# A two-layer gated transformer on one core: the first half's experts as dense units around the second half's sorted tiles

## The diff under test

Half 0 no longer has tiles. Its eight experts become dense units like those of the first layer, with four `up` chunks, and a `down` cut into four `part`s. The shared unit and six experts stand ahead of the 15 tiles of half 1, with the chain of half 1 between their pieces; the shared unit of half 1 and the last two experts stand behind them. All of We1 is loaded once for these units and split into high and low parts. The scatters are issued in four pairs, and pairs two to four wait for the `up` chunk before them. SyncE issues the fifteen We1 loads first and then the rows; TensorE reads each tile's expert number just before the tile. The output's second half is stored first. Beside this the second attention scales its queries and takes its exponentials straight out of PSUM.

```diff
-    units = expert_units(1, 0) + expert_units(1, 1) + expert_units(3, 0) + expert_units(3, 1)
+    AHEAD = 6
+    ahead_of_tiles = [(3, 0, E)] + [(3, 0, e) for e in range(AHEAD)]
+    behind_tiles = [(3, 1, E)] + [(3, 0, e) for e in range(AHEAD, E)]
+    units = expert_units(0) + expert_units(1) + ahead_of_tiles + behind_tiles
     unit_at = {unit: u for u, unit in enumerate(units)}
...
+    def parts_of(unit):
+        return [("part", *unit, i) for i in range(HB)]
+
+    def add_second_units(mine, between, last):
+
+        rest = list(between)
+
+        def some():
+            if rest:
+                schedule.extend(rest.pop(0))
+
+        for unit in mine:
+            schedule.extend(("up", *unit, c) for c in range(0, HC1 // 2))
+            if last is not None and last[0] == 1:
+                schedule.append(("down", *last))
+                last = None
+            some()
+            schedule.extend(("up", *unit, c) for c in range(HC1 // 2, HC1))
+            some()
+            if last is not None:
+                schedule.extend(parts_of(last)[0:HB // 2])
+                some()
+                schedule.extend(parts_of(last)[HB // 2:])
+                schedule.append(("down", *last))
+                some()
+            last = unit
+        schedule.extend(parts_of(last))
+        schedule.append(("down", *last))
         return rest
...
+    into_ff1 = with_gaps(norm_items(3, 0) + [("xbias", 3, 0), ("r1", 0), ("logits", 3, 0), ("top", 3, 0)], ("xhat",))
+    splits = [("split", "we1", i) for i in range(E + 1)]
+    rest = add_units(expert_units(0)[n_tail:], one_by_one(
         [("stats", 1, 1), ("xhat", 1, 1), ("k1", 0), ("xT", 1, 1), ("logits", 1, 1), ("top", 1, 1), ("v1", 0),
          ("hot", 1, 1), ("weights", 1, 1), ("k1", 1), ("v1", 1), ("wT", 1, 1), ("b2", 1, 1)]))
-    attend1 = {p: with_gaps(norm_items(2, p) + [("q1", p), ("s1", p), ("pT1", p), ("o1", p)], ("xhat", "s1"))
-               for p in range(2)}
-    into_ff1 = {p: with_gaps(norm_items(3, p) + [("xbias", 3, p), ("r1", p), ("logits", 3, p), ("top", 3, p)],
-                             ("xhat",)) for p in range(2)}
-    chain = [[]] + attend1[0] + into_ff1[0]
+    chain = [[]] + attend1[0] + into_ff1
     chain = [(rest[k] if k < len(rest) else []) + items for k, items in enumerate(chain)]
-    chain[2] = [("split", "we1", 0)] + chain[2]
+    chain = [splits[k:k + 1] + items for k, items in enumerate(chain)]
     chain[0] = [("consts",)] + chain[0]
-    rest = add_units(expert_units(1, 1), chain)
-    first, second = expert_units(3, 0)[0], expert_units(3, 1)[0]
-    schedule.append(("down", *units[unit_at[first] - 1]))
+    rest = add_units(expert_units(1), chain)
+    scatters = [("scatter", i) for i in range(HB)]
+    rest = [sum(rest, []) + [("stats", 2, 1)], [("hot", 3, 0)], [("xhat", 2, 1)], [("xT", 2, 1), ("weights", 3, 0)],
+            [("q1", 1)], [("s1", 1)], [("wT", 3, 0)], [("pT1", 1)], [("o1", 1)], [("stats", 3, 1), ("b2", 3, 0)], [],
+            [("xhat", 3, 1)], [("xT", 3, 1)], [("r1", 1), ("xbias", 3, 1)], [], [("logits", 3, 1)], [],
+            [("top", 3, 1)], [("hot", 3, 1), ("rank",), scatters[0]], [], [("tiles",), scatters[1]], [("pages",)],
+            [("weights", 3, 1), scatters[2]], [("bias",), ("wT", 3, 1)], [("b2", 3, 1), scatters[3]], [("yslots",)]]
+    rest = add_second_units(ahead_of_tiles, rest, units[unit_at[ahead_of_tiles[0]] - 1])
     for items in rest:
         schedule.extend(items)
-
-    scatters = {p: [("scatter", p, i) for i in range(HB)] for p in range(2)}
-    schedule += [("up", *first, 0), ("up", *first, 1), ("up", *first, 2), ("hot", 3, 0), ("rank", 0),
-                 ("up", *first, 3), ("scatter", 0, 0), ("stats", 2, 1), *scatters[0][1:], ("tiles", 0),
-                 ("xhat", 2, 1), ("weights", 3, 0), ("down", *first), ("xT", 2, 1), ("bias", 0), ("q1", 1),
-                 ("wT", 3, 0), ("s1", 1), ("b2", 3, 0), ("yslots", 0), ("pT1", 1), ("o1", 1)]
-    between = {0: [("stats", 3, 1)], 4: [("xhat", 3, 1)], 6: [("xT", 3, 1)], 7: [("xbias", 3, 1)], 8: [("r1", 1)],
-               11: [("logits", 3, 1)], 13: [("top", 3, 1)], 17: [("hot", 3, 1), ("rank", 1), *scatters[1]],
-               19: [("tiles", 1)], 21: [("weights", 3, 1)], 24: [("bias", 1), ("wT", 3, 1)],
-               27: [("b2", 3, 1), ("yslots", 1)]}
-    between = {divmod(k, 2): items for k, items in between.items()}
-    between[TILES + 6, 0] = [("gather", 0)]
-    tile_items(between)
-    schedule.append(("gather", 1))
-    schedule.extend(("up", *second, c) for c in range(HC1))
-    schedule.append(("comb", 0))
-    schedule.append(("down", *second))
-    schedule.append(("comb", 1))
+    tile_items()
+    schedule.append(("gather",))
+    add_second_units(behind_tiles, [], None)
+    schedule.insert(-1 - HB, ("comb",))
...
-        we1 = sb("we1", [C, 1, HID1])
-        we1_hi, we1_lo = sb("we1_hi", [C, 1, HID1], F32R), sb("we1_lo", [C, 1, HID1], F32R)
-        tile_w1_0 = sb("tile_w1", [C, TILES, HID1])
-        xs_0 = sb("xs_0", [128, TILES, C])
+        we1 = sb("we1", [C, E + 1, HID1])
+        we1_hi, we1_lo = sb("we1_hi", [C, E + 1, HID1], F32R), sb("we1_lo", [C, E + 1, HID1], F32R)
...
             load(we1[:, 0, :], t["L1_ffn_Ws1"], "we1")
+            load(we1[:, 1:], t["L1_ffn_We1"].rearrange("e c h -> c e h"), "we1")
             load(be1[:], t["L1_ffn_be1"], "be1")
...
-            def load_w1(p, js):
-
-                for j in js:
-                    e = sp.snap(e_regs[j], min_val=0, max_val=E - 1)
-                    if p:
-                        sp.wait_ge(w1_landed[j], 16)
-                    sp.dma_start(w1_tile(p, j), t["L1_ffn_We1"][bass.ds(e, 1), :, :].rearrange("a c h -> (a c) h")) \
-                        .then_inc(w1_landed[j], 16)
-
-            def load_xs(p, g):
-
-                pages = xs_hbm[p].rearrange("(j s) c -> j s c", s=128)
+            sp.wait_ge(tile_e_ready, 1)
+            sp.reg_load(e_regs, tile_e[0:1, :])
+            sp.reg_load(page_regs, page_of[0:1, :])
+            wait_read(sp, ("down", 1, 1, E - 1))
+            for j in range(TILES):
+                e = sp.snap(e_regs[j], min_val=0, max_val=E - 1)
+                sp.dma_start(w1_tile(j), t["L1_ffn_We1"][bass.ds(e, 1), :, :].rearrange("a c h -> (a c) h")) \
+                    .then_inc(w1_landed[j], 16)
+            sp.wait_ge(scattered, 16 * 2 * HB)
+            pages = xs_hbm.rearrange("(j s) c -> j s c", s=128)
+            for g in range(TGROUPS):
                 for j in group_tiles(g):
                     page = sp.snap(page_regs[j], min_val=0, max_val=E * PAGES - 1)
-                    sp.dma_start(x_rows[p][:, j, :], pages[bass.ds(page, 1), :, :].rearrange("a s c -> (a s) c")) \
+                    sp.dma_start(x_rows[:, j, :], pages[bass.ds(page, 1), :, :].rearrange("a s c -> (a s) c")) \
                         .then_inc(xs_landed[g], 16)
 
-            def load_tiles(p):
-
-                sp.wait_ge(tile_e_ready, p + 1)
-                sp.reg_load(e_regs, tile_e[0:1, p, :])
-                sp.reg_load(page_regs, page_of[0:1, p, :])
-                load_w1(p, range(0, 5))
-                sp.wait_ge(scattered[p], 16 * 2 * HB)
-                if p:
-                    for g in range(TGROUPS):
-                        sp.wait_ge(xs_landed[g], 16 * len(group_tiles(g)))
-                load_xs(p, 0)
-                for g in range(1, TGROUPS):
-                    load_w1(p, range(3 * g + 2, 3 * g + 5 if g < TGROUPS - 1 else TILES))
-                    load_xs(p, g)
-
-            def store_ys(p):
-
-                for g in range(TGROUPS):
-                    js = group_tiles(g)
-                    wait_read(sp, ("dnt", p, js.stop - 1))
-                    wait_read(sp, ("dnt", p, js.stop - 2))
-                    sp.dma_start(ys_hbm[p][128 * js.start:128 * js.stop, :].rearrange("(j s) c -> s j c", s=128),
-                                 x_rows[p][:, js.start:js.stop, :]).then_inc(ys_stored[p], 16)
-
-            load_tiles(0)
-            wait_read(sp, ("down", 1, 1, E - 1))
-            load_tiles(1)
-            store_ys(0)
-            store_ys(1)
-            for i in range(B):
+            for g in range(TGROUPS):
+                js = group_tiles(g)
+                wait_read(sp, ("dnt", js.stop - 1))
+                wait_read(sp, ("dnt", js.stop - 2))
+                sp.dma_start(ys_hbm[128 * js.start:128 * js.stop, :].rearrange("(j s) c -> s j c", s=128),
+                             x_rows[:, js.start:js.stop, :]).then_inc(ys_stored, 16)
+
+            for i, b in enumerate([*range(HB, B), *range(HB)]):
                 sp.wait_ge(x_ready, i + 1)
-                sp.dma_start(out[i], x[:, i, :]).then_inc(stored, 16)
+                sp.dma_start(out[b], x[:, b, :]).then_inc(stored, 16)
...
+                elif item[0] == "up":
+                    latest_up = item
                 elif item[0] == "scatter":
-                    _, p, i = item
```

(205 more changed lines are left out.)

74 lines of the change are left out of this document (31 added, 43 removed).

## The program it belongs to

```python
def _L1_ffn_ref(x, Wr1, br1, Wr2, br2, Ws1, bs1, Ws2, bs2, We1, be1, We2, be2):
    xf = x.reshape(-1, C)
    logits = relu(xf @ Wr1 + br1) @ Wr2 + br2
    tg, ti = top_k(softmax(logits), 2)
    tg = softmax(tg / 2)
    out = silu(xf @ Ws1 + bs1) @ Ws2 + bs2
    for e in range(8):
        h = silu(xf @ We1[e] + be1[e]) @ We2[e] + be2[e]
        out = out + sum(tg * (ti == e))[:, None] * h
    return out
# x = x + tanh(gate) * block(layernorm(x)) for attention 0, experts 0, attention 1, experts 1
```

## The kernel as it stood

| What | us |
|---|---|
| median of three runs | 319.5 (317.81 to 319.92) |
| the profiled execution | 322.19, span of its instructions 320.5 |
| TensorE matmul busy | 270.5 (84%) |
| VectorE busy | 192.9 (60%) |
| ScalarE busy | 154.9 (48%) |
| GpSimd busy | 93.9 (29%) |

### One profiled run, no edit

How to read it: one execution, slowest core, us unless ns; L and a number is a source line. 1 busy time by engine, 2 the same in 40 slices (tenths; PEclk the granted TensorE clock), 3 DMA queues, 4 the chain that set the end, 5 groups by cost and what they waited for, 6 DMA issues and landing times.

```text
span 320.5 us, 6233 instructions
## 1 busy us (share of the span) xinstructions
PE 270.5 (84%) x2073; PEld 233.9 (73%) x2073; DVE 192.9 (60%) x614; ACT 154.9 (48%) x374; POOL 93.9 (29%) x140
## 2 busy tenths in 40 slices
PE   1999987999989988899999997868998939599960
PEld 0577855788878777788888985747898929599950
DVE  2789836778899975376776686863545511122232
ACT  2483466778876665233323443321678412246430
POOL 1265012578844341030020010821003600170053
PEclk9999999799999999999999999795899975899996
DMA  7899884000000000100000000168600188631132
GB/s 185 281 296 281 186 176 94 1 6 3 28 0 2 3 0 2 36 2 0 2 0 0 3 0 2 42 207 242 193 0 18 51 287 264 188 89 47 33 92 66
DMA packets 30847, 27.31 MB, mean 85 GB/s; under 512 B 2705, under 2 KB 24329, under 8 KB 30816
## 3 DMA queue, kind: packets, MB, share of 16 engines
q1 hardware_dynamic: 29408, 24.45, 26.9%
q0 software_dynamic: 1408, 2.46, 2.7%
HBM read 19.17 MB, written 7.73 MB: 84 GB/s over the span
## 4 chain that ended last, share of the span: by engine, by line
PE 49%; DVE 19%; issue 13%; POOL 8%; DMA 4%; SPq 3%; ACT 2%; POOLq 0%; DVEq 0%; ACTq 0%
PE bank L1386 11%; PE bank L1361 6%; PE bank L1373 4%; PE bank L1194 4%; PE bank L1196 3%; PE bank L1195 3%; PE bank L1179 3%; POOL p_sb L625 3%; DVE xhat_sb L895 3%; DVE sum_sb L832 3%; PE bank L1139 2%; DMA ctx_tok_sb<-in_ctx 2%; POOL w_q_sb L664 2%; DVE x_sb L1119 2%; PE bank L1150 2%
## 5 line engine op out<-in xcount | busy, mean ns | idle before, releaser
L779 ACT ACTIVATE p_sb<-bank,bias_t_sb 128x128 f32<-128x128 f32 x120 | 33.9, 372 | 37.1 <-PE bank L1361 37.0
L625 POOL TENSOR_TENSOR p_sb<-p_sb,recip_sb 128x480 f32<-128x480 f32 x32 | 31.6, 987 | 52.0 <-DVE recip_sb L835 52.0
L768 ACT ACTIVATE hT_sb<-bank,cols_sb 128x512 f32<-128x512 f32 x40 | 27.1, 690 | 38.8 <-PE bank L1196 38.7
L1373 PE MATMUL bank<-we_sb,p_sb 128*128 x240 | 33.8, 288 | 4.0 <-issue 4.0
L1373 PEld LDWEIGHTS bank<-we_sb,p_sb 128*128 128x128 f32 x240 | 31.1, 203 | 5.3 <-issue 5.2
L673 POOL TENSOR_TENSOR rstd_sb<-veps_sb,minus_half_sb 128x4 f32<-128x4 f32 (+1 forms) x11 | 10.6, 966 | 80.8 <-DVE veps_sb L887 80.5
L1386 PEld LDWEIGHTS bank<-w_sb,hT_sb 128*128 128x128 f32 x256 | 30.4, 192 | 2.0 <-issue 1.3
L1386 PE MATMUL bank<-w_sb,hT_sb 128*128 128x128 f32 x256 | 31.5, 276 | 0.0
L1119 DVE SCALAR_TENSOR_TENSOR x_sb<-bank,wts_sb,x_sb 128x128 f32<-128x128 f32 x64 | 18.0, 344 | 17.6 <-PE bank L1386 17.6
L652 POOL DMA_INDIRECT xs_hbm<-xhat_sb,slots_sb x16 | 15.7, 983 | 40.9 <-DVE slots_sb L809 36.7
L1150 PE MATMUL bank<-ident_sb,p_sb 128*120 128x128 f32 x128 | 19.8, 280 | 7.7 <-POOL p_sb L625 7.4
(11 more groups left out here) (221 smaller groups left out, 593.2 us busy)
## 6 DMA issues: line engine op xcount, KB each, us to landing
xs_hbm<-col_rows_sb SPq DMA_DIRECT2D x2, 2048.0 KB, 19.7
tile_w_sb<-in_L_ffn_We SPq DMA_DIRECT2D x15, 256.0 KB, 4.0
w_sb<-in_L_ffn_We SPq DMA_DIRECT2D x8, 256.0 KB, 3.7
w_after_sb<-in_L_ffn_We SPq DMA_DIRECT2D x7, 256.0 KB, 3.7
w_kv_sb<-in_L_xattn_w_kv SPq DMA_DIRECT2D x2, 512.0 KB, 6.9
w_sb<-in_L_ffn_w SPq DMA_DIRECT2D x1, 1024.0 KB, 11.0
xs_sb<-xs_hbm SPq DMA_DIRECT2D x15, 64.0 KB, 2.9
w_kv_sb<-xs_hbm SPq DMA_DIRECT2D x15, 64.0 KB, 2.6
```

The lines of the kernel that those rows point to most:

```text
L625: nc.gpsimd.tensor_tensor(p0[j % 4], p0[j % 4], recip0[:, j % 2, :].unsqueeze(2) .broadcast_to([128, HG, SK]), ALU.mult).then_inc(probs_re ...
L768: nc.scalar.activation(hT[:, u % 2, c, :], ps(item)[:, :], ACT.Relu if n == 1 else ACT.Silu, bias=cols[:, col:col + 1]).then_inc(read(item ...
L779: last = nc.scalar.activation(hT_t[:, u % RING, c, :], ps(item)[:, 128 * c:128 * (c + 1)], ACT.Silu, bias=bias_t[:, p, c, j:j + 1])
L1373: last = nc.tensor.matmul(dst[:, 0:C], hT_t[:, slot, c, :], we2[:, bass.ds(e, 1), c, :].rearrange("p a h -> p (a h)"), start=(c == 0), sto ...
```

## Expected

It took TensorE alternating with chains of waits as the bound: dense units from 194.5, first transpose about 265, tiles to 299, three units 20, additions and store 3.4, about 322.5 against 320.5; forecast 321 us, range 312 to 328.

## On the chip

The edit cost 2.4% of the run time.

The changed kernel took 327.2 us, the median of ten runs (325.88 to 329.22), where the kernel before took 320.5 us, the median of ten as well (317.62 to 325.70). The ratio is 1.024, with a 95% interval of 1.020 to 1.028: slower, by 2 to 3%. The profiled execution took 327.2 us, with a span of 325.4 us. Times of different sessions differ by a per cent, so ratios to the kernel before are compared, and traces are compared by stage.

A forecast was written before the change was run, and what follows sets the result against it.

The forecast's parts named there:

- the mechanism: Ahead of half 1's tiles: all fifteen We1 loads go before any rows, so TensorE stalls 13 us and the clock falls.
- three close chances: For the whole kernel: faster by over 1% 0.27, within 1% 0.36, slower by over 1% 0.37.
- a first transpose at 265: Start of half 1's tiles: We1 loads of 13.6 us, then 2 to 3 us for first rows; 263 before.
- a stall in which the clock falls: Between the dense units ahead and the first transpose: TensorE, done at 252, stands for 13 us.
- tiles of 34 us: Half 1's fifteen tiles, without the long wait and the pause in the middle: 34 us, to 299.
- three units of 20 us: Behind the tiles: three dense units add 20 us and hide the gather, but cost as much as the old tail.
- 3.4 us of additions and store: End of the kernel: the last additions and the store take 3.4 us, to about 322.5.
- the stretch ahead of the tiles: From 194.5: five and a half units and about 9 us of small products, TensorE there at 238 to 240, VectorE 242.
- The time from the page numbers to the first rows: From 242 to about 265: SyncE's 7 us, We1 loads of 13.6 us at 289 GB/s, rows 2 to 3 us.
- The way to the other side: Around the tiles' start: loads land while units ahead run, clock stays up, tiles follow without a stall; end at 309.

## Review

### Why the prediction missed

**The main cause of the slower time is the order of the loads.** The change puts all fifteen We1 loads of 256 KB ahead of the first sorted rows, so that SyncE issued these only 9.1 us after the first load. TensorE finished the dense units ahead of the tiles and stood for 6.62 us, and the tiles then began at half the clock. With nothing else changed than the rows loaded between the We1 loads, as the kernel before had them, the wait was 0.75 us, the clock stayed at 1.00, and the kernel went from 2.4% slower to 1.4% faster than the kernel before (ratios 1.024 and 0.986, each to the kernel before in its own session; by the times, from 327.2 to 319.2 us). The eight dense units are therefore not what made it slower: with the rows in between, the rest of the change gains more than they add.

**The prediction saw the mechanism, and sized the end too low.** It forecast 321 us (range 312 to 328), no clear change, though the largest of its three close chances, 0.37, stood on slower by over 1%. The sum ran from a first transpose at 265, a stall in which the clock falls, tiles of 34 us, three units of 20 us and 3.4 us of additions and store: a span of 322.5. Measured were 268.4, 32.9 us, 19.4 us and 4.7 us: 325.4. Each stage from the first rows on was right within 2 us (57.4 us forecast in all, 57.0 measured).

**The step that failed is the stretch ahead of the tiles.** The prediction said that TensorE is at the place of the page numbers at 238 to 240 and that they are ready at 242; TensorE was there at 248.0, and they were written at 250.2 to 250.6. The work itself was counted nearly right: 44 us from 194.5, where the trace has 46.8 from 193.4, of which 1.8 are a `down` of the first layer that was left out. What the sum put at nothing were the waits in it: 2.6 us for the normed rows, 1.3 us at the attention's output and 2.5 us for the routing's selection, with some 1.4 us of slow clock behind the first. Together that is 7.8 us. With one of the three products of each `up` chunk left out, 5.6 us of TensorE's work ahead of the page numbers, these waits grew from 6.4 to 9.1 us, the page numbers came only 2.0 us earlier, and the time stayed at 327.2 us (ratio 1.010). So the length of this stretch is set by the chain of half 1 at least as much as by the units, and a sum of work alone is too short.

**A second error made up for part of it.** The time from the page numbers to the first rows was put at 23 us and measured 17.8. SyncE issued the first load 3.4 us after the page numbers and not 7: the reading of thirty numbers into its registers took 3.1 us in place of the 5.65 read before. From the first load to the first rows 14.4 us passed where about 16 were forecast: the loads ran at 363 GB/s from 258 to 264 us, where 289 had been read from a stretch with rows among them. TensorE's units ended at 261.7 and not at 252. So the stall was 6.6 us, half of the 13 forecast, and the first rows came 3.4 us later than forecast; that these were not later still is luck, since the two errors have nothing to do with each other.

**The rest of the miss is the level.** The prediction added up a span, 322.5 against 320.5, and gave a time of 321, as if the span of the profiled run of before stood for its median of 319.5. That run had taken 322.2 us, above the median of 319.5, so its span of 320.5 lay 1 us above the median; the profiled run of after took its median, 327.2, with a span 1.8 us below. That makes 3 of the 6.2 us between 321 and 327.2.

**The way to the other side was the right one to name.** The prediction said that if the rows landed while the units ahead still run, the clock would stay up and the kernel end at 309. Rows between the loads came close to that: TensorE waited 0.75 us, the clock stayed at 1.00, and the span was 317.0. The mechanism was right; the page numbers came 8 us later than counted there too, at 250.6.

**Other ways to the same wait agree.** Moving one expert unit from behind the tiles into the wait brought the ratio from 1.024 to 1.001 and the wait to 0.83 us. Working the page numbers out one step earlier, ahead of a unit's additions, brought the wait to 4.27 us and the ratio to 0.998.

The Trainium skill, page "DMA: Bandwidth & Descriptors", section "Queues, rings and completion order", says that each DMA engine takes the descriptors of a ring in order. The traces fit this and do not prove it: four tiles' rows behind fifteen We1 loads were used at 268.4, and behind five at 262.9, with the page numbers at about the same time, but SyncE also issued them 5.6 us later. Whether the issuing or the queue of full DMA engines (a share of 0.99 from 258 to 264 us) held them back, no run here separates. The section "Issuing engines are not separate DMA queues" of that page says that transfers of different issuers share the sixteen engines. The traces agree: the last scatter landed in 5.71 us among We1 loads, and in 3.46 us where fewer had been issued.

### What to carry to other kernels

Loads of one queue should be issued in the order in which they are needed: a small load that opens a stage belongs behind only as much of the big ones as its first steps use. When a stage is read as a sum of work, add the waits of the serial chain that is woven into it, since taking work away may only lengthen them. Before a gain or loss is put down to new work, put back the small reorderings that came with it, one at a time.

### What had not been expected of the hardware

- Reading thirty numbers into SyncE's registers took 5.65 us of the chain in the kernel before and 3.1 us in the changed one, for the same number of reads. The kernel before had itself read them in 3.15 us for half 0 (1.68 and 1.47), so its later reading was the slow one. Why was not tried.
- Where the kernel before read fifteen numbers into TensorE's registers, in the middle of the tiles of half 1, TensorE waited 3.5 us. With one number read ahead of each tile no such wait shows: from 276.5 us on the tiles of the changed kernel follow each other at 1.79 us.
- The same short waits were followed by different clocks. After 0.75 and 1.45 us of waiting the first two tiles went up in 2.02 us at a clock of 1.00, and with seven experts ahead, after 0.83 and 1.45 us, in 3.20 us at a mean clock of 0.82 over 8 us. After the wait of 2.60 us for the normed rows the clock had a mean of 0.67 from 205 to 209 us in the changed kernel, and stayed at 1.00 in the kernel with earlier page numbers, after the same 2.60 us. What tells them apart stays open.
